# A graph attention layer with residual and normalisation: roots at the end by ScalarE and VectorE, and new orders of the first batches

## The edit

Three things are changed. At the end, the roots of batch 15 are taken as a square root on ScalarE (`deviation`, with EPS as its bias from the new column eps_col) and a reciprocal on VectorE (`last_inverse`); a load of ScalarE's table for the root is set off by a dummy instruction behind the last `copy_pT`. Batch 14 is normalised by GpSimd's `normal`, as the batches before it, and stored in two halves; ScalarE's normalisations of tiles 0 and 1 of batch 15 (`first_normal`) stand between its roots. The check takes fewer steps on VectorE: one instruction instead of four, two sums over 64 columns on TensorE, and a maximum of the sums. At the start, the orders of batches 0 to 2 differ on TensorE, ScalarE and VectorE, and ScalarE does the cosines between its two copies of x. The loop for batches 2 to 14 has the same text.

```diff
@@ SyncE
             k = (LAST - 1) % YBUF
-            sp.wait_ge(late_y_ready, NT)
-            sp.dma_start(out_v[LAST - 1], y_sb[k][:]).then_inc(stored[k], 16)
+            for lo in (0, 2):
+                sp.wait_ge(y_ready, NT * (LAST - 1) + lo + 2)
+                sp.dma_start(out_v[LAST - 1][:, lo:lo + 2], y_sb[k][:, lo:lo + 2]).then_inc(stored[k], 16)
@@ GpSimd
             root(LAST - 1)
-            k = (LAST - 1) % 2
-            nc.gpsimd.tensor_tensor(late_shift[:], neg_mean[k][:], rstd[k][:], ALU.mult).then_inc(shift_ready, 1)
-            last_root(0, 2)
-            last_root(2, 3)
-            last_root(3, 4)
+            normal(LAST - 1)
@@ TensorE
             weigh(0, 2)
+            score(2, 0)
             transpose_p(1, 0)
             weigh(0, 3)
-            score(2, 0)
             weigh(1, 0)
...
             pe.wait_ge(off_ready, 1)
-            nc.tensor.matmul(xT_ps[0:1, 0, 0:1], off_row[:], ones_col[:], start=True, stop=True).then_inc(off_sum, 1)
+            pe.wait_ge(off_step, 3)
+            to = xT_ps[0:1, 0, 0:B * NT]
+            nc.tensor.matmul(to, ones_col[:], off_b[:], start=True, stop=False)
+            nc.tensor.matmul(to, ones_col[:], off_c[:], start=False, stop=True).then_inc(off_sum, 1)
@@ ScalarE
+            def deviation(lo, hi):
+                act.wait_ge(last_moments_ready, hi)
+                nc.scalar.activation(spread[:, lo:hi], mean_var[LAST % 2][:, lo:hi, 1], ACT.Sqrt,
+                                     bias=eps_col[:]).then_inc(spread_ready, 1)
...
             nc.scalar.activation(table[:, 0:1], ones_col[:], ACT.Sin).then_inc(table_ready, 1)
+            whole_half(0)
             cosines()
-            whole_half(0)
             whole_half(1)
...
             lift(1, 1)
+            lift(1, 2)
             exponents(0, 3)
-            lift(1, 2)
             copy_pT(0, 2)
+            lift(1, 3)
             exponents(1, 0)
             copy_pT(0, 3)
-            lift(1, 3)
             exponents(1, 1)
             copy_pT(1, 0)
...
             for t in range(NT):
                 copy_pT(LAST, t)
-            late_normal(LAST - 1)
...
+            nc.scalar.activation(table[:, 0:1], ones_col[:], ACT.Sqrt).then_inc(table_ready, 1)
+            deviation(0, 2)
+            first_normal(0)
+            deviation(2, 3)
+            first_normal(1)
+            deviation(3, 4)
@@ VectorE
+            def last_inverse(lo, hi, spreads):
+                k = LAST % 2
+                dve.wait_ge(spread_ready, spreads)
+                if lo == 0:
+                    dve.wait_ge(y_ready, NT * (LAST - 1))
+                nc.vector.reciprocal(rstd[k][:, lo:hi], spread[:, lo:hi]).then_inc(last_inverse_ready, 1)
...
             sum_terms(0)
+            sum_terms(1)
             root_of_a(0)
             sign_of_a(0)
             root_of_a(1)
             sign_of_a(1)
-            sum_terms(1)
             sum_terms(2)
             add_adj(0, 0)
+            keep_terms()
             root_of_a(2)
             root_of_a(3)
             whole_half(0)
-            keep_terms()
             add_up(0, 0)
...
             add_adj(1, 1)
-            turn_x(3)
             add_adj(1, 2)
             add_up(1, 1)
-            add_up(1, 2)
+            turn_x(3)
             add_adj(1, 3)
             invert_sums(0)
+            add_up(1, 2)
             add_up(1, 3)
             add_adj(2, 0)
             residual(0, 0, 1)
             residual(0, 1, 2)
+            residual(0, 2, 3)
             row_stats(0, 0, 1)
-            residual(0, 2, 3)
...
-            nc.vector.tensor_scalar(off_c[:], sum_all[:], N - 0.5, None, ALU.is_lt).then_inc(off_step, 1)
-            dve.wait_ge(off_step, 4)
-            nc.vector.tensor_tensor(off_c[:], off_c[:], off_a[:], ALU.is_gt).then_inc(off_step, 1)
...
+            nc.vector.scalar_tensor_tensor(off_c[:], sum_all[:], N - 0.5, off_a[:], ALU.is_lt,
+                                           ALU.is_gt).then_inc(off_ready, 1)
             dve.wait_ge(off_sum, 1)
-            nc.vector.tensor_copy(off_int[:], xT_ps[0:1, 0, 0:1]).then_inc(off_known, 1)
+            nc.vector.reduce_max(off_int[:], xT_ps[0:1, 0, 0:B * NT], axis=AX.X).then_inc(off_known, 1)
```

More of the change, by code:

```diff
@@ L132, in gnn_resnorm_kernel @@
         off_c = sb("off_c", [P, B * NT], f32)
-        off_row = sb("off_row", [P, 1], f32)
         off_int = sb("off_int", [1, 1], i32)
@@ L709, in _ @@
             lift(2, 1)
+            copy_pT(1, 3)
             lift(2, 2)
-            copy_pT(1, 3)
+            lift(2, 3)
             high(4)
-            lift(2, 3)
             exponents(2, 1)
@@ L1002, in _ @@
             residual(0, 1, 2)
+            residual(0, 2, 3)
             row_stats(0, 0, 1)
-            residual(0, 2, 3)
             add_adj(2, 1)
             add_up(2, 0)
+            row_stats(0, 1, 2)
+            add_adj(2, 2)
             residual(0, 3, 4)
-            invert_sums(1)
-            add_adj(2, 2)
-            row_stats(0, 1, 2)
-            turn_x(4)
-            row_stats(0, 2, 3)
-            add_adj(2, 3)
-            add_up(2, 1)
-            row_stats(0, 3, 4)
-            add_up(2, 2)
+            turn_x(4)
+            add_adj(2, 3)
+            row_stats(0, 2, 3)
+            row_stats(0, 3, 4)
+            add_up(2, 1)
+            add_up(2, 2)
+            invert_sums(1)
             add_up(2, 3)
```

65 lines of the change are left out of this document (24 added, 41 removed).

## The computation

```python
def _L0_gnn_ref(hidden, adj, A_interval, a_rel, t_rel, time_w):      # called with (x, adj, adj, ...)
    e_struct = jnp.einsum('bid,bjd,rd->bijr', hidden, hidden, a_rel)
    tenc = jax.lax.stop_gradient(jnp.cos(A_interval[..., None] * time_w))
    e_time = jnp.einsum('bijt,rt->bijr', tenc, t_rel)
    e = jax.nn.leaky_relu(e_struct + e_time, negative_slope=LRELU_SLOPE)
    idx = jnp.clip(adj - 1, 0, 4)[..., None]
    sel = jnp.take_along_axis(e, idx, axis=-1)[..., 0]
    alpha = jnp.where((adj >= 1) & (adj <= 5), sel, NEG)
    alpha = jax.nn.softmax(alpha, axis=-1)
    return jnp.einsum('bij,bjd->bid', alpha, hidden)
x = _layernorm(x + _L0_gnn_ref(x, adj, adj, L0_gnn_a_rel, L0_gnn_t_rel, L0_gnn_time_w), axis=-1)
```

## The kernel as it stood

| | |
|---|---|
| median of 3 runs | 144.45 us (144.42 to 144.85) |
| the profiled execution, its own time | 144.49 us |
| its span in the trace | 142.5 us |
| granted clock of TensorE, mean | 0.994 |
| busy: PE, DVE, ACT, POOL | 136.6 (96%), 132.8 (93%), 131.6 (92%), 92.6 (65%) |
| moved | 28.80 MB, mean 202 GB/s |

### Profiler output for the unedited kernel

One profiled execution on the slowest core, in us unless ns is written; L12 is line 12 of the kernel. 1 busy time (PEld: TensorE's weight loads), 2 busy tenths in 40 slices (PEclk: granted clock), 3 DMA queues, 4 the chain that ended last, 5 costly groups with the idle time before them and its releaser, 6 DMA issues.

```text
span 142.5 us, 3453 instructions
## 1 busy us (share of the span) xinstructions
PE 136.6 (96%) x987; PEld 123.8 (87%) x987; DVE 132.8 (93%) x456; ACT 131.6 (92%) x285; POOL 92.6 (65%) x157
## 2 busy tenths in 40 slices
PE   7999999999999999999999999999999999999950
PEld 7648989989999999999999999999999998999940
DVE  4799999999999999999999999999999989989983
ACT  4799999999999999999999999999999999899851
POOL 2131507736969595986959596895959598751871
PEclk9999999999999999999999999999999999999997
DMA  2999967999989999999999899989684202211025
GB/s 79 317 318 192 328 81 247 224 300 178 348 134 311 207 325 204 327 168 308 191 328 169 287 222 271 237 282 365 207 231 170 74 0 78 74 46 30 5 74 147
DMA packets 52928, 28.80 MB, mean 202 GB/s; under 512 B 28329, under 2 KB 44718, under 8 KB 52910
## 3 DMA queue, kind: packets, MB, share of 16 engines
q1 hardware_dynamic: 52608, 28.45, 75.1%
q10 hardware_dynamic: 302, 0.14, 0.4%
HBM read 24.38 MB, written 4.19 MB: 201 GB/s over the span
## 4 chain that ended last, share of the span: by engine, by line
PE 92%; DVE 4%; DMA 1%; issue 1%; ACT 1%; POOL 0%; DVEq 0%
PE o_ps L513 38%; PE pT_ps L500 19%; PE ring L489 10%; PE ring L490 10%; PE ring L491 10%; PE ring L485 1%; PE ring L513 1%; DMA w_rows<-in_L_gnn_time_w_dram 1%; DVE y_sb L925 1%; PE xT_ps L466 1%; PE o_ps L485 1%; DVE mean_var L937 0%; PE ring L480 0%; DVE theta L782 0%; DVE stats L930 0%
## 5 line engine op out<-in xcount | busy, mean ns | idle before, releaser
L513 PE MATMUL o_ps<-x_sb,pT_sb 128*128 128x128 f32 x480 | 58.8, 275 | 0.0
L513 PEld LDWEIGHTS o_ps<-x_sb,pT_sb 128*128 128x128 f32 x480 | 57.2, 192 | 1.4 <-ACT pT_sb L658 0.2
L650 ACT ACTIVATE p_sb<-e_sb,low_all 128x512 f32<-128x512 f32 x64 | 46.9, 739 | 0.0
L872 DVE CUSTOM_DVE_ANT_0 e_sb<-ring,near_sb 128x512 f32<-128x512 f32 x63 | 42.6, 679 | 1.4
L861 DVE SCALAR_TENSOR_TENSOR near_sb<-adj_sb,ring 128x512 f32<-128x512 int32 x57 | 38.7, 678 | 2.7 <-issue 1.0
L658 ACT COPY pT_sb<-pT_ps 128x512 f32<-128x512 f32 x62 | 37.1, 603 | 2.4 <-PE pT_ps L500 2.1
L643 ACT ACTIVATE ring<-ring,c_lift 128x512 f32<-128x512 f32 x57 | 37.7, 677 | 1.0 <-DVE near_sb L861 0.5
L500 PE MATMUL pT_ps<-ident,p_sb 128*128 128x128 f32 x248 | 36.9, 273 | 0.0
L500 PEld LDWEIGHTS pT_ps<-ident,p_sb 128*128 128x128 f32 x248 | 29.9, 142 | 4.9 <-ACT p_sb L650 0.8
L373 POOL TENSOR_TENSOR halves<-xT_rooted,halves 128x512 fp32r<-128x512 f32 x13 | 16.6, 1277 | 24.3 <-ACT halves L631 24.3
L489 PE MATMUL ring<-halves 128*128 128x512 f32 x60 | 27.5, 458 | 0.0
(11 more groups left out here) (109 smaller groups left out, 111.8 us busy)
## 6 DMA issues: line engine op xcount, KB each, us to landing
adj_sb<-in_adj_dram SPq DMA_DIRECT2D x15, 1024.0 KB, 6.5
x_sb<-in_x_dram SPq DMA_DIRECT2D x15, 256.0 KB, 6.6
out_dram<-y_sb SPq DMA_DIRECT2D x15, 256.0 KB, 5.1
x_blk<-in_x_dram SPq DMA_DIRECT2D x52, 64.0 KB, 5.4
adj_sb<-in_adj_dram SPq DMA_DIRECT2D x4, 256.0 KB, 4.0
x_sb<-in_x_dram SPq DMA_DIRECT2D x2, 128.0 KB, 2.3
out_dram<-y_sb ACTq DMA_DIRECT2D x1, 128.0 KB, 1.9
out_dram<-y_sb SPq DMA_DIRECT2D x1, 128.0 KB, 1.9
```

Source lines behind the costliest of these rows:

```text
L513: last = nc.tensor.matmul(to, pT_sb[b % 2][:, c, t, :], x_sb[b % XBUF][:, c, :], start=(c == 0), stop=(c == NT - 1))
L650: nc.scalar.activation(p_sb[k][:, t, :, :].rearrange("p c q -> p (c q)"), e_sb[k][:, t, :], ACT.Exp, bias=low_all[:, at:at + 1], scale=-1. ...
L872: nc.vector.tensor_tensor_reduce(out=e_sb[k][:, t, :], in0=score_bank(b, t), in1=near_sb[at % NEARBUF][:], scale=-SLOPE * BIG, scalar=3.0e ...
```

## Measured

Run time stayed within half a per cent, down by 0.47%.

The changed kernel took **144.14 us** (median of 22 runs, 143.63 to 145.26) against 144.78 us for the kernel before on the same chips (22 runs, 144.37 to 146.77): ratio 0.9953, 95% interval 0.9935 to 0.9971. The ratio makes it 0.47% faster; 0.63 us, or 0.44%, were forecast from 144.49. The two medians are 0.64 us apart, but four of the 22 executions before took 146.63 to 146.77, in a slower state that the ratio leaves out, and without them the median before is 144.66 and the difference 0.52.

A forecast was written before the change was run, and what follows sets the result against it. TensorE was taken to bound the kernel, never waiting in the 8.09 us loop, so only start and end could move: 144.49 - 0.58 (end) - 0.05 (start) = 143.86, forecast 143.9, range 143.5 to 144.4.

The forecast's parts named there:

- ScalarE's small root: Batch 15's roots at the end: a small ScalarE instruction on [128 x 1] priced at 0.17 us, from c_lift.
- rival 1: At the end, the SBUF lock (0.25) or longer hops, such as a 0.35 root (0.15): 144.05 to 144.3 us, 17%.
- 0.58 us earlier: At the end: last_normal of the last tile starts at ~138.91 instead of 139.49.
- the start's 0.05: Gain taken for the whole start, cosines and new orders: 0.05 us, between a loss of 0.3 and a gain of 0.4.
- W(1,0): TensorE's weigh of batch 1, tile 0: the tight place behind copy_pT(1,0), could start ~19.63, with semaphore ~19.68.
- The swap: At the start, ScalarE's plain copy of x ahead of the cosines: first score 0.07 us earlier, worth 0.07.
- 1.17 forecast: At the end, from last_normal(3) to off_int written: 1.17 us as before, no gain or loss, -0.2 to +0.2.
- The store's cover: At the end: the last store lands with 0.75 us left to the end of the span, either way.
- GpSimd against VectorE: At the end: last_first_shift, if 0.05 later than ~137.06, waits behind GpSimd's normal until ~137.39, making the end 0.25 later.
- 144.9 was a rival: ScalarE's table switch near the end: load plus drain, 2.66 us by the skill, not hidden; 144.8 or 144.9 us, 4%.
- signs of being right: Batch 2's first transpose at 26.5 to 26.7, 8.09 iterations, table load before 136.3, last_y(3) within 0.1, later end intervals as forecast.
- signs of being wrong: TensorE waiting over 0.1 at two early places, last_first_shift longer than 0.15, ScalarE idle after the table load under 0.2 us.

The follow-up runs named there:

- start_only: The kernel before with the new orders of batches 0 to 2 and the cosines between the copies, old end: 144.55 us, ratio 0.999.
- check_only: The kernel before with only the new, shorter check, keeping the old roots and old start: 144.59 us, ratio 1.0009.
- check_early: The changed kernel with off_c taken ahead of the last last_inverse instead of behind the last normalisation: 143.80 us, ratio 0.9926 to the kernel before.
- check_mid: The changed kernel with off_c moved ahead of VectorE's second bn_aggr, under TensorE's last weighs: 143.61 us, ratio 0.9933 to the kernel before.
- table_more: The changed kernel with two more ScalarE table loads behind the last copy_pT, ahead of the roots: 147.26 us, ratio 1.0174 to the kernel before.

## Looking back

### Why the prediction was right, and where its steps missed

1. **What bounds the kernel.** As forecast: 8.09 us an iteration in both kernels, TensorE's part unchanged, and the gain behind the last weigh.
2. **The end, the order of events.** The steps came in the order worked out. Three of those on the path came within 0.05: deviation(0,2) at 136.65 (136.63), last_y(3) at 137.51 (137.46), bn_aggr(3) at 138.22 (138.17). Between them last_inverse(0,2) and last_first_shift were 0.11 to 0.12 late (136.98, 137.18), which last_y(3)'s wait for TensorE took up. The table load was hidden (over at 136.25, forecast before 136.3).
3. **The end, the size.** The mis-sized term is ScalarE's small root: 0.28 to 0.30, where I took 0.17 from c_lift. The value that rival 1 named, 0.35, was nearer, and the 0.15 that it priced is what was lost (0.16). A nearer row stood in the trace of before: the dummies behind the table loads, on ScalarE and [128 x 1] as well, take 0.20. The dummy square root of the changed kernel takes 0.20 too, so it is not the function that costs more; the roots of the path read their bias from eps_col, and those take 0.28 to 0.30. That it is this bias column is what is left, no run shows it alone. From deviation(2,3) to first_normal(1) are 0.20, where I took 0.14, which helps put deviation(3,4) at 138.56 (138.48); from there to last_inverse(3,4) are 0.31, where I took 0.24: last_normal(3) at 139.07, not 138.91. The term "0.58 us earlier" measured 0.42 (139.49 to 139.07), or 0.45 from the last weigh.
4. **What made up for it** was in no term: the closing behind off_int took 1.79 instead of 1.87, and what lies outside the span 0.17 less. From the profiled executions: -0.45 to last_normal(3), nothing to off_int, -0.08 in the closing, -0.17 outside the span, +0.03 ahead of the last weigh: -0.67, against -0.66 measured and -0.63 forecast. The total is so close because two terms too large (the end's 0.58, the start's 0.05) and two that were missing cancel: that is luck. A part of the closing is the reading of off_int, which takes SyncE 0.53 instead of 0.62. The median, 144.14, lies just above the 143.7 to 144.1 that had 50%, in the band of rival 1; but that band was counted from 144.49, and the kernel before stood higher beside it. The ratio times 144.49 gives 143.81.
5. **The start, 0.05.** The place named as tight, W(1,0), had no stall; copy_pT(1,0) took 0.59, not 0.66. From S(1,0) to T(2,0) are 15.96 us instead of 15.94, so nothing is won or lost in the new orders. The swap is worth between 0 and 0.15 by when x lands and how long TensorE's products with zeros take. The way that it takes is the one worked out: c_wide holds its transpose at 6.02 in `start_only` as at 6.03 before, and S(1,0) comes through add_adj(0,0), at 10.54 instead of 10.69. Only, the 0.07 was a single value for something that is 0 or 0.15.
6. **The check.** 1.17 forecast, 139.07 to 140.24 = 1.17 measured. Its two sums take 139.61 to 139.99, 0.38, between the bounds of 0.19 and 0.61 and next to the 0.40 taken; `check_only` agrees: 3.31 behind the last weigh, and 3.29 before.
7. **The store's cover** was wrong: "The last store has its 0.75 us of cover either way". I counted to the span's end and left out that SyncE must see the landing and close. `check_early` and `check_mid` put the end 2.3 behind the issue, so the cover was 0.28 after, and 142.52 - 139.87 - 2.3 = 0.35 before. It didn't matter for the change, but it is all that an earlier check can win.
8. **GpSimd against VectorE** cost 0.04 of the 0.25 feared, and nothing at the end. The Trainium skill's rule of "SBUF — State Buffer", section "SBUF: two separate sides", that the two exclude each other for the whole instruction, is not what the rows of this case show, and here the measurement decides: last_first_shift, 137.18 to 137.38, lies wholly inside the record of the second normal, 137.11 to 137.56, and off_b's step at 132.09, 0.23 long, inside that of GpSimd's power, 131.93 to 132.97. The prediction had last_first_shift wait until ~137.39 if it came 0.05 later than ~137.06; it came 0.12 later and didn't wait. Why off_b's third step took 0.33 beside the normals stays open.
9. **The table switch.** The Trainium skill, "ScalarE: Activation LUTs", section "What ACT_TABLE_LOAD costs", gives 1283 ns for the load: the rows have 1.28. Its drain of about 1380 ns isn't seen in any of the four loads of `table_more` and the changed kernel; each dummy stands 1.29 behind the start of its load. By that figure 144.9 was a rival; it fell.
10. **The signs.** Of the signs of being right, T(2,0) (26.66), the iterations (8.09), the table load and off_int (1.17) were met; last_y(3) missed by 0.01 (0.11 behind the last W), and last_normal(3) by more (1.67 behind it, not 1.5 to 1.6). Two of the signs of being wrong came: last_first_shift took 0.20, over 0.15, and ScalarE was idle behind the table load for 0.19, under 0.2. The first cost nothing at the end. The second came because the dummy behind the load took 0.20, where 0.14 were worked out; the load was hidden all the same.

### What to carry to other kernels

At the end of a kernel count every small instruction and every change of engine on the path, and price an instruction by a row of the same form: a square root of one column with a bias column took 0.29 us, the same function without one 0.20 and a copy-like instruction 0.17, and there were two of the first on the path. When the path to the last store has been shortened, look at what runs beside it: a check that needed nothing of the last tile, put in a gap of an engine that waits, gave another 0.28 us, while the further shortening of the path that was tried, 0.10, didn't reach the end. A term that holds only if nothing else stands right behind it (the cosines) should be given as 0 to its size, not as its size.
